# Mixture of experts: 16 full and seven half blocks of slots in place of 23 full ones

**Profile.** How to read it: one execution, slowest core, us unless ns; L and a number is a source line. 1 busy time by engine, 2 the same in 40 slices (tenths; PEclk the granted TensorE clock), 3 DMA queues, 4 the chain that set the end, 5 groups by cost and what they waited for, 6 DMA issues and landing times.

```text
span 584.4 us, 13632 instructions
## 1 busy us (share of the span) xinstructions
PE 538.1 (92%) x4437; PEld 494.3 (85%) x4437; DVE 479.3 (82%) x1097; ACT 380.5 (65%) x1143; POOL 155.5 (27%) x189
## 2 busy tenths in 40 slices
PE   5678789899888899999999999999999999999993
PEld 4565576666656599999999999999999999999993
DVE  4665687787787798978989998999899989998588
ACT  2397798898899723337667766777677757775330
POOL 2300000000000021022535453545355544532100
PEclk9889999999999999989999999999999999999998
DMA  7776520336121110715577657675667577760552
GB/s 220 236 167 209 153 70 28 95 82 215 39 74 37 38 37 19 268 58 164 194 231 232 231 192 223 231 237 189 228 212 254 182 222 224 238 180 19 172 180 99
DMA packets 72763, 93.20 MB, mean 159 GB/s; under 512 B 12085, under 2 KB 59829, under 8 KB 72469
## 3 DMA queue, kind: packets, MB, share of 16 engines
q1 hardware_dynamic: 67829, 81.71, 43.6%
q0 software_dynamic: 4608, 10.63, 6.3%
q10 hardware_dynamic: 288, 0.39, 0.3%
HBM read 73.19 MB, written 13.16 MB: 148 GB/s over the span
## 4 chain that ended last, share of the span: by engine, by line
PE 59%; issue 30%; DVE 8%; ACT 1%; POOL 1%; DMA 1%; POOLq 0%; SPq 0%; ACTq 0%; DVEq 0%
PE scores L934 20%; PE products_pv L948 14%; PE turned L948 14%; PE misc L934 7%; PE turned L920 2%; DVE X L1618 2%; DVE ht_lo L1415 1%; DVE row_hot L1522 1%; DMA w<-in_L_xattn_Wv_dram 1%; PE misc L995 1%; POOL q_rows L399 1%; DVE ht_hi L1409 0%; PE scores L735 0%; DVE pj_lo L1394 0%; PE misc L749 0%
## 5 line engine op out<-in xcount | busy, mean ns | idle before, releaser
L1036 ACT ACTIVATE prob<-scores,negmax 128x154 f32<-128x154 f32 x256 | 97.4, 399 | 26.4 <-DVE negmax L1224 26.3
L1133 ACT ACTIVATE h_f<-scores,b_now 128x256 f32<-128x256 f32 x186 | 78.1, 471 | 53.7 <-PE scores L934 34.2
L1066 ACT ACTIVATE pj_hi<-raw_pj 128x512 fp32r<-128x512 f32 x100 | 60.3, 628 | 69.1 <-PE turned L948 69.1
L934 PE MATMUL scores<-rows_turned_hi,fc_hi 128*128 128x256 f32 x372 | 104.6, 281 | 0.0
L934 PE MATMUL scores<-rows_turned_hi,fc_lo 128*128 128x256 f32 x372 | 104.4, 281 | 0.0
L934 PE MATMUL scores<-rows_turned_lo,fc_hi 128*128 128x256 f32 x372 | 104.4, 281 | 0.0
L1415 DVE TENSOR_TENSOR ht_lo<-h_f,ht_hi 128x512 fp32r<-128x512 f32 x124 | 85.5, 689 | 3.4
L1224 DVE TENSOR_REDUCE negmax<-scores 128x2 f32<-128x308 f32 x128 | 59.4, 473 | 33.4 <-PE scores L811 32.4
L948 PE MATMUL products_pv<-pj_hi,ht_hi 128*128 128x256 f32 x248 | 72.7, 293 | 0.2
L934 PEld LDWEIGHTS scores<-rows_turned_lo,fc_hi 128*128 128x128 f32 x372 | 71.2, 191 | 0.0
L948 PE MATMUL turned<-pj_hi,ht_hi 128*128 128x256 f32 x248 | 70.0, 282 | 0.0
(11 more groups left out here) (193 smaller groups left out, 1366.3 us busy)
## 6 DMA issues: line engine op xcount, KB each, us to landing
raw_pj<-in_L_ffn_Wproj_dram SPq DMA_DIRECT2D x46, 512.0 KB, 4.8
raw_fc<-in_L_ffn_Wfc_dram SPq DMA_DIRECT2D x23, 1024.0 KB, 4.8
q_rows<-q_hi SPq DMA_DIRECT2D x56, 64.0 KB, 2.0
vs<-v_blocks SPq DMA_DIRECT2D x4, 640.0 KB, 4.8
z_of_choice<-z_rows SPq DMA_DIRECT2D x4, 640.0 KB, 6.7
X<-in_x_dram SPq DMA_DIRECT2D x8, 256.0 KB, 4.0
x_rows<-y SPq DMA_DIRECT2D x8, 256.0 KB, 2.1
raw_fc<-in_L_ffn_Wfc_s_dram SPq DMA_DIRECT2D x2, 1024.0 KB, 5.8
```

Source lines behind the costliest of these rows:

```text
L934: last = mm(h_bank[p][:, c * BN:(c + 1) * BN], w[:, k, hid], xx[:, k, :], start=k == 0 and i == 0, stop=k == KC - 1 and i == 2)
L1036: last = A(prob[:, n, h * KV:(h + 1) * KV], s_bank[(g * UNITS + u) % S_BANKS][:, (h - h0) * KV:(h - h0 + 1) * KV], ACT.Exp, bias=negmax[:, ...
L1066: A(pj_hi[slot][:, 2 * p:2 * p + 2, :], raw_pj[slot][:, 2 * p:2 * p + 2, :], ACT.Copy).then_inc(pj_his, 1)
L1133: last = A(h_f[:, p, c, :], h_bank[p][:, c * BN:(c + 1) * BN], ACT.Gelu_apprx_tanh, bias=b1_now[:, par, 2 * p + c:2 * p + c + 1])
```

**Old kernel.**

| what | value |
|---|---|
| time, median of three | 588.48 us |
| the profiled execution's own time | 586.1 us |
| its span | 584.4 us |
| TensorE products busy | 538.1 us, 92% |
| VectorE busy | 479.3 us, 82% |
| ScalarE busy | 380.5 us, 65% |
| GpSimd busy | 155.5 us, 27% |
| DMA | 93.20 MB, mean 159 GB/s |

**Task.**

```python
xf = layernorm(x).reshape(2048, 256)
shared = gelu(xf @ Wfc_s + bfc_s) @ Wproj_s + bproj_s          # 256 -> 1024 -> 256
probs = softmax(xf @ Wr)                                       # 8 experts
topk_p, topk_i = top_k(probs, 2); topk_p /= topk_p.sum(-1)
for e in range(8):
    h = gelu(xf @ Wfc[e] + bfc[e]) @ Wproj[e] + bproj[e]
    routed += h * gate[:, e]                                   # gate is 0 where e was not chosen
x = x + tanh(g_ffn) * (shared + routed)
```

**Modification.** The routed slots become 16 full blocks and seven half blocks of 128 slots, full and half alternating for the first 14, then nine full ones. Slots go from 5,888 to 5,120 (46 columns of 128 to 40). An expert with an odd number of half blocks puts its last one into a half block, or, when none of the seven is free, into the half of a full one. Working out where, and which expert each block has, adds operations to `places`. TensorE, ScalarE and VectorE get a second loop, one for the alternating part and one for the rest.

```diff
-BLOCKS = TILES * TOPK // BT + NE - 1
-ROWS = BLOCKS * BN
-QS = ROWS // P
+FULL, HALF = TILES * TOPK // BT, NE - 1
+BLOCKS = FULL + HALF
+QS = FULL * BT + HALF + HALF % 2
+ROWS = QS * P
+ALTERNATE = 2 * HALF
...
+        def tiles_of_block(t):
+
+            return 1 if t < ALTERNATE and t % 2 else BT
+
+        def first_tile(t):
+
+            if t >= ALTERNATE:
+                return (t - HALF) * BT
+            return FULL * BT + t // 2 if t % 2 else t
...
             def gather_x(t):
 
                 pool.wait_ge(xt_full, t + FIRST)
-                for i in range(BT):
+                tiles, q = tiles_of_block(t), first_tile(t)
+                for i in range(tiles):
                     nc.gpsimd.indirect_dma_start(out=xr[:, i, :], out_offset=None, in_=x_rows,
-                                                 in_offset=bass.IndirectOffsetOnAxis(ap=src_row[:, BT * t + i:BT * t + i + 1], axis=0),
...
             def scatter_z(t, par):
 
-                for i in range(BT):
...
+                q = first_tile(t)
+                for i in range(tiles_of_block(t)):
...
                 for k in range(KC):
-                    for i in range(BT):
+                    for i in range(tiles):
                         last = nc.tensor.transpose(x_bank[:, (k * BT + i) * P:(k * BT + i + 1) * P], xr[:, i, k * P:(k + 1) * P], ident[:, :])
                 last.then_inc(xt_full, 1)
...
-                                last = mm(h_bank[p][:, c * BN:(c + 1) * BN], w[:, k, hid], xx[:, k, :],
+                                last = mm(h_bank[p][:, c * BN:c * BN + tiles * P], w[:, k, hid], xx[:, k, 0:tiles * P],
                                           start=k == 0 and i == 0, stop=k == KC - 1 and i == 2)
...
-            def block_of(n, load, slot, next_x):
-                first_layer(n, load, range(PAIRS))
+            def block_of(n, load, slot, next_x, tiles=BT, next_tiles=BT, arrivals=None):
+                first_layer(n, load, range(PAIRS), tiles)
                 if next_x:
-                    turn_x(n + 1, next_x)
-                second_layer(n, load, slot, range(BT))
+                    turn_x(n + 1, next_x, next_tiles, arrivals)
+                second_layer(n, load, slot, range(tiles), BT // tiles)
...
-            with pe.Fori(0, (BLOCKS - 1) // 2) as i:
-                block_of(i * 2 + FIRST, i * 2 + 1, 1, "routed")
-                block_of(i * 2 + FIRST + 1, i * 2 + 2, 0, "routed")
+            block_of(FIRST - 1, 0, 0, "routed", arrivals=1)
+            with pe.Fori(0, HALF) as i:
+                block_of(i * 2 + FIRST, i * 2 + 1, 1, "routed", BT, 1, i + 1)
+                block_of(i * 2 + FIRST + 1, i * 2 + 2, 0, "routed", 1, BT, i + 2)
+            with pe.Fori(HALF, (BLOCKS - 1) // 2) as i:
+                block_of(i * 2 + FIRST, i * 2 + 1, 1, "routed", arrivals=i * 2 + 2 - HALF)
+                block_of(i * 2 + FIRST + 1, i * 2 + 2, 0, "routed", arrivals=i * 2 + 3 - HALF)
...
-                    last = A(h_f[:, p, c, :], h_bank[p][:, c * BN:(c + 1) * BN], ACT.Gelu_apprx_tanh,
+                    last = A(h_f[:, p, c, 0:tiles * P], h_bank[p][:, c * BN:c * BN + tiles * P], ACT.Gelu_apprx_tanh,
...
-                V.tensor_tensor(ht_lo[:, pair, :], h_f[:, p], ht_hi[:, pair, :].bitcast(FP32), ALU.subtract).then_inc(h_ready, 1)
...
+                V.tensor_tensor(ht_lo[:, pair, rows], h_f[:, p, :, rows], ht_hi[:, pair, rows].bitcast(FP32), ALU.subtract).then_inc(h_ready, 1)
...
-                outputs(n, par, 1)
+                if tiles > 1:
+                    outputs(n, par, 1)
...
-                link(V.tensor_tensor(over[:, :, :], a[:, TILES, :].unsqueeze(2).to_broadcast([P, NE, NE]),
-                                     thresholds[:, :].unsqueeze(1).to_broadcast([P, NE, NE]), ALU.is_gt))
-                link(V.tensor_reduce(blocks_of[:, :], over[:, :, :], axis=AX.X, op=ALU.add))
-                link(V.tensor_tensor(over[:, :, :], before_e[:, :, :], blocks_of[:, :].unsqueeze(1).to_broadcast([P, NE, NE]), ALU.mult))
-                link(V.tensor_reduce(start[:, :], over[:, :, :], axis=AX.X, op=ALU.add))
-
-                V.tensor_tensor(end[:, :], start[:, :], blocks_of[:, :], ALU.add)
+                every = over[:, :, :, :].rearrange("p k e j -> p (k e) j")
+                for k in range(2):
+                    last = V.tensor_tensor(over[:, k], a[:, TILES, :].unsqueeze(2).to_broadcast([P, NE, NE]),
+                                           thresholds[:, k, :].unsqueeze(1).to_broadcast([P, NE, NE]), ALU.is_gt)
+                link(last)
+                link(V.tensor_reduce(blocks_of[:, :, :].rearrange("p k e -> p (k e)"), every, axis=AX.X, op=ALU.add))
+                link(V.tensor_tensor(blocks_of[:, 0, :], blocks_of[:, 0, :], blocks_of[:, 1, :], ALU.subtract))
+                for k in range(2):
+                    last = V.tensor_tensor(over[:, k], before_e[:, :, :], blocks_of[:, k, :].unsqueeze(1).to_broadcast([P, NE, NE]), ALU.mult)
+                link(last)
+                link(V.tensor_reduce(start[:, :, :].rearrange("p k e -> p (k e)"), every, axis=AX.X, op=ALU.add))
+
+                V.tensor_scalar(near_at[:, :], start[:, 1, :], float(BN), None, ALU.mult)
+                V.tensor_scalar(far_from[:, :], blocks_of[:, 1, :], float(BN), None, ALU.mult)
+                V.tensor_tensor(odd_e[:, :], blocks_of[:, 0, :], iota_n[:, :], ALU.mult)
                 V.tensor_tensor(slot[:, :, :], misc[0][:, 0:P].rearrange("p (t e) -> p t e", e=NE), a[:, 0:TILES, :], ALU.add)
-                link(V.tensor_scalar(thresholds[:, :], start[:, :], float(BN), None, ALU.mult))
-                link(V.tensor_tensor(slot[:, :, :], slot[:, :, :], thresholds[:, :].unsqueeze(1).to_broadcast([P, TILES, NE]), ALU.add))
+                link(V.tensor_tensor(end[:, :], start[:, 1, :], blocks_of[:, 1, :], ALU.add))
+
+                link(V.tensor_scalar(odd_at[:, :], start[:, 0, :], end[:, NE - 1:NE], None, ALU.add))
+                link(V.tensor_scalar(odd_min[:, :], odd_at[:, :], float(FULL), None, ALU.min))
+                link(V.tensor_scalar(odd_min[:, :], odd_min[:, :], end[:, NE - 1:NE], None, ALU.max))
+                link(V.tensor_tensor(odd_at[:, :], odd_at[:, :], odd_min[:, :], ALU.add))
+                V.tensor_tensor(far[:, :, :], slot[:, :, :], far_from[:, :].unsqueeze(1).to_broadcast([P, TILES, NE]), ALU.is_ge)
+                V.tensor_scalar(end[:, :], end[:, :], float(BT), None, ALU.mult)
+                link(V.tensor_scalar(far_by[:, :], odd_at[:, :], float(P), None, ALU.mult))
+                link(V.tensor_tensor(far_by[:, :], far_by[:, :], far_from[:, :], ALU.subtract))
+                link(V.tensor_tensor(far_by[:, :], far_by[:, :], near_at[:, :], ALU.subtract))
+                V.tensor_tensor(slot[:, :, :], slot[:, :, :], near_at[:, :].unsqueeze(1).to_broadcast([P, TILES, NE]), ALU.add)
+                link(V.tensor_tensor(far[:, :, :], far[:, :, :], far_by[:, :].unsqueeze(1).to_broadcast([P, TILES, NE]), ALU.mult))
+                link(V.tensor_tensor(slot[:, :, :], slot[:, :, :], far[:, :, :], ALU.add))
...
                 link(V.tensor_reduce(block_f[:, :], passed[:, :, :], axis=AX.X, op=ALU.add))
+
+                link(V.tensor_tensor(passed[:, :, :], odd_at[:, :].unsqueeze(1).to_broadcast([P, BLOCKS, NE]),
+                                     iota_b[:, :].unsqueeze(2).to_broadcast([P, BLOCKS, NE]), ALU.is_equal))
+                link(V.tensor_tensor(passed[:, :, :], passed[:, :, :], odd_e[:, :].unsqueeze(1).to_broadcast([P, BLOCKS, NE]), ALU.mult))
+                link(V.tensor_reduce(odd_f[:, :], passed[:, :, :], axis=AX.X, op=ALU.add))
+                link(V.tensor_tensor(block_f[:, :], block_f[:, :], odd_f[:, :], ALU.subtract))
```

More of the change, by code:

```diff
@@ L137, in build @@
         iota_b = sb("iota_b", [P, BLOCKS])
+        iota_n = sb("iota_n", [P, NE])
         before_e = sb("before_e", [P, NE, NE])
@@ L224, in build @@
         work = sb("work", [P, TOPK, TILES, NE])
[L225 to L228, removed]
+        over = sb("over", [P, 2, NE, NE])
+        thresholds = sb("thresholds", [P, 2, NE])
+        blocks_of = sb("blocks_of", [P, 2, NE])
+        start = sb("start", [P, 2, NE])
         end = sb("end", [P, NE])
+        odd_at = sb("odd_at", [P, NE])
+        odd_min = sb("odd_min", [P, NE])
+        odd_e = sb("odd_e", [P, NE])
+        far_from = sb("far_from", [P, NE])
+        near_at = sb("near_at", [P, NE])
+        far_by = sb("far_by", [P, NE])
+        far = sb("far", [P, TILES, NE])
+        odd_f = sb("odd_f", [P, BLOCKS])
         passed = sb("passed", [P, BLOCKS, NE])
@@ L339, in build @@
         xr_in = sem("xr_in")
+        xr_half_in = sem("xr_half_in")
         xt_full = sem("xt_full")
@@ L433, in build, with tiles_stored @@
         H0 = PAIRS
+        def tiles_of_block(t):
[4 more added lines that the diff above has]
+            return FULL * BT + t // 2 if t % 2 else t
+        def tiles_stored(par, t):
```

(92 more changed lines are left out.)

14 lines of the change are left out of this document (7 added, 7 removed).

**Effect.** Change in run time: -3.3%.

The changed kernel takes 567.96 us (median of five runs, 566.41 to 569.66) against 588.14 us for the kernel before in the same comparison (587.62 to 589.92): the ratio is 0.9665, 95% interval 0.9632 to 0.9697. The forecast was 574 us in a range from 566 to 588.

What follows compares the result with a forecast made beforehand. The prediction took the routed blocks to be bound by TensorE. From 588.5 us it took 19.6 for seven half blocks and added 4.5 for placement and 0.5 for the second loop: 574 us, range 566 to 588.

Steps and rivals of the forecast that it cites:

- Products of 128 columns: First layer of a half block: 48 products, paced by the stationary load at 0.112 us each; halving columns saves almost nothing.
- The strongest way to the other side: 128-column products run slower per column: 0.234 us each gives 612 us, 0.2 us about 600 us; slower overall 0.18.
- The half block: Routed half block on TensorE: 48 x 0.112 + 24 x 0.117 + 0.25 = 8.4 us instead of 11.7, 3.2 us less.
- lateness of VectorE: VectorE's first split of the next weights comes some 0.4 us late, leaving 2.8 us per half block, 19.6 for seven.
- The pace of the full blocks: Routed full blocks: products of 256 columns start 0.117 us apart, 11.7 us a block; no change of pace was forecast.
- The placement: Serial VectorE chain before the slot table: about twenty added operations, near 5 us, of which some 4.5 us reach TensorE.
- The second loop: The added loop over the routed blocks costs 0.5 us.
- the first term: Gain in the routed blocks from seven half blocks: 2.8 us each, 19.6 us in all.

**Why the prediction was right, and where its sum was off.**

**The main cause.** The kernel is 20.2 us faster (ratio 0.9665) because TensorE, which bounds the routed blocks, has 24 second-layer products fewer in each of seven half blocks. With only these products put back the kernel took 584.48 us against 567.96, and the alternating part, the 14 blocks that became full and half in turn, 159.33 us in place of 141.94: 17.4 of the 22.5 us that this part had gained (164.47 before). VectorE and ScalarE kept their smaller work in that run, and it did not help: TensorE was busy in all 159.33 us.

**Products of 128 columns.** The prediction said that they cost what the load of the stationary operand costs, 0.112 us, read from the slot table's products of 46 columns, so that a first layer with half the columns is hardly shorter. The trace shows 0.111 us. With the first layer put back to 256 columns the alternating part grew by 2.8 us for 336 products, 2.0 us of it in the half blocks themselves, 0.006 us for each product. The Trainium skill says in "TensorE: Matmul & The Clock Gate", section "LDWEIGHTS (loading the stationary operand)", that a load takes the number of its columns divided by 1.2, in ns, which an estimate puts at 107 ns for 128 columns. This case agrees in the spacing: at 40, 46 and 128 moving columns products start 0.109 to 0.112 us apart, and so do the loads, though each is recorded as 0.19 us long. On the same page of the Trainium skill the section "Back-to-back issue gap" gives about 81 ns for products of 128 columns; these 32-bit ones don't reach that in a stream, and the measurement decides. That the load is the cause is argued from these rows; no run changed the size of the stationary operand.

**The strongest way to the other side**, a slower rate per column for short products (600 to 612 us), did not happen. The table's products of 46 columns could not exclude it; those of 128 columns in the changed kernel, 0.111 us apart, do.

**The half block.** The prediction had 8.4 us plus 0.4 us of lateness of VectorE. It takes 8.87 us, with a gap of 0.35 us between its last product and the next block's first, of which 0.18 us are TensorE waiting for the low parts of the next weights. Both terms were right, and so was the mechanism of the second: all seven half blocks take 8.87 us, whether the products of their second layer start 0.117 or 0.113 us apart, and what the faster ones save is added to the wait (0.11 us in the first half block, 0.18 to 0.20 in the others). The end of a half block is set by VectorE. A small error lies in the block of before: the prediction took 8.4 us from the 11.66 us of its window, but a block lasts 11.75 us. A half block and a full one with all 256-column products 0.117 us apart take 20.51 us against 23.50 for two full ones, 2.99 us less where the prediction had 2.8, so 20.9 us for seven and not 19.6.

**The pace of the full blocks** is the term that was mis-sized, by not being there. The prediction left all full blocks at 11.7 us. In the changed kernel those between the half blocks take 11.23 to 11.65 us, and those at the end 11.75 and 11.55 us in turn, since in some layers, the first as well as the second, the 48 products start 0.113 us apart and not 0.117. From the transposes for the first routed block to the last of the kernel this and the half blocks give 293.7 - 270.2 = 23.4 us (263.74 to 557.42 before, 270.76 to 541.00 after), where the prediction had 19.6. Seven pairs at the slower pace make 20.9 of them; some 2.5 us are this pace, 1.6 in the alternating part (141.94 us against 7 x 20.51) and 0.9 behind it (116.54 us against 117.47 for ten blocks). Why it changed is open: the obvious suspect, that new small buffers had moved the second pair of weight buffers by 512 bytes, was tried both ways, and every routed block of the old kernel stayed at 11.75 us while the changed one kept its 11.55. The old kernel shows the 0.113 us too, in the first layer of its second block (from 216.92 us), in the second layer that follows its half-clock stretch (254.91, 255.03, 255.14 us) and in that of its last block:

```profile
569.87 0.28 PE L948 MATMUL products_pv<-pj_hi,ht_hi 128*128 128x256 f32 x1
569.98 0.28 PE L948 MATMUL products_pv<-pj_lo,ht_hi 128*128 128x256 f32 x1
570.09 0.28 PE L948 MATMUL products_pv<-pj_hi,ht_lo 128*128 128x256 f32 x1
```

So it isn't a property of half blocks. Nor do code and addresses alone decide it: between the transposes for the third and the fourth shared block the changed kernel takes 11.56 us, and the one that differs from it only in the columns of later half blocks 11.76.

**The placement.** The prediction had 4.5 us for about twenty more linked operations. VectorE's chain grew from 6.49 to 11.04 us, 4.6 us, and the placement stretch, from the first transpose of the expert part to that for the first routed block, from 65.80 to 69.87 us. With the old placement rule in the new blocks it took 65.50 us. So the placement costs 4.1 to 4.4 us by these traces. All four with the longer chain have 69.87 to 70.23 us and the three with the old one 65.50 to 67.51, so single pairs lie between 2.4 and 4.7 us. The size was right, and the path was another: the prediction had the lateness arrive at the slot table, where TensorE had waited before, and it arrives two layers earlier. TensorE waits 3.96 us for the first hidden rows of the third shared block, and its granted clock falls to half within that idle time, for 6.8 us (240.6 to 247.4 us); the 26 products that fall in it start 0.213 us apart and lose 2.5 us. Before, it waited 0.45 us at the table and had 3.4 us of half clock behind it, 16 products and 1.5 us. The sums are 6.5 and 2.0 us, 4.5 us apart, near the 4.1 us of the stretch. The half clock was not in the prediction. Part of the agreement is luck: the added 1.0 us of half clock stands against the wait at the table, which went, and against the part of VectorE's 4.6 us that TensorE did not have to wait for (its wait is 3.96 us). Nor is it shown that the long wait made the half clock last 6.8 us: the kernel before with an unused buffer of 512 bytes had 6.8 us of it as well, behind a wait of 0.66 us at the table, and a stretch of 67.51 us.

**The second loop**, priced at 0.5 us, costs nothing that the trace shows: TensorE waits 0.19 us before the block at the change of loops, as it does behind the other half blocks, and that block takes 11.65 us.

**The sum.** 23.4 us gained in the routed part less 4.1 us of placement is 19.3 us, against 20.2 us between the medians. The prediction's 14.5 us lacked 3.8 us of the first term, the 0.5 us that the loop did not cost, and had the second almost right. Of the 3.8 us some 2.5 are the pace, and 1.3 the half block, priced a little too high. Single profiled executions differ by up to 3 us before the expert part begins (197.9 to 200.9 us in the traces of this study, the later ones with more half clock in the attention, up to 20 us of it), so stretches were compared and not spans.

**What to carry to other kernels.**

Before halving a block, ask which operand each product holds still: where the weights do, fewer moving rows saved almost nothing here (0.111 us at 128 columns, 0.117 at 256), and where the rows do, whole products go. A good number for a short product can come from a short product that the trace already has, even one of a quite different stage; it holds for the new length only if the pace does not change in between, which is the rival to price. Work that a new layout needs on a serial chain of small operations (4.6 us for some twenty) was paid almost in full here, a wait of 3.96 us, since TensorE had little slack behind that chain, and it belongs in the sum from the start.

**What the runs showed of the hardware that was not expected.**

Identical streams of products (128 x 128 stationary, 256 moving columns) run at one of two paces, 0.117 or 0.113 us from start to start, for a whole layer of 48 at a time, 0.2 us each. Moving a buffer by 512 bytes left the old kernel's routed blocks at 11.75 us and the changed kernel's last ones at 11.55 and 11.75 in turn. Two traces of kernels that are the same up to there differ in the pace of one layer (11.56 and 11.76 us). What selects the pace was not found.

Within an idle time of 3.96 us TensorE's granted clock fell to half (1.2 GHz) and stayed there for 6.8 us, and products of 256 columns started 0.213 us apart, 1.8 times the 0.117 us at the full 2.4 GHz. With the old placement code and waits of 0.25 and 0.45 us the half clock lasted 3.4 us, and in a third trace, with a wait of 0.66 us, 6.8 us.
